# A memset on GpSimd ahead of every indirect transfer of the layers and the message pass

## The edit

One memset of 128 x 128 float32 zeros on GpSimd stands ahead of each indirect gather of the layers and each indirect scatter of the message pass. It writes to `rows_out`, which no engine uses in these stages. A new semaphore counts the memsets, and each group of five waits until those of all groups before it are done.

```diff
+        paused = psem("paused")
...
+        pause = rows_out[:, :].rearrange("p k t d -> p (k t d)")[:, 0:C * P].rearrange("p (c d) -> p c d", c=C)
...
                         for s in range(SLOTS - 1 if kept else SLOTS):
                             n = i * SLOTS + s
+                            made = i * (SLOTS - 1) + s if kept else n
                             pool.wait_ge(idx_ready[s], i * 16 + 16)
                             at_least(pool, sums_made, n - SLOTS + 1)
+                            at_least(pool, paused, made * C)
                             nc.gpsimd.sem_inc(pool_go, 1)
                             for c in range(C):
+                                nc.gpsimd.memset(pause[:, c, :], 0.0).then_inc(paused, 1)
                                 nc.gpsimd.indirect_dma_start(
                                     out=rows[:, s, c, :], out_offset=None, in_=htab,
...
                             pool.wait_ge(slots_ready[s], i * 16 + 16)
                             pool.wait_ge(msg_ready, i * SLOTS + s + 1)
+                            at_least(pool, paused, (i * SLOTS + s) * C)
                             nc.gpsimd.sem_inc(pool_go, 1)
                             for c in range(C):
+                                nc.gpsimd.memset(pause[:, c, :], 0.0).then_inc(paused, 1)
                                 nc.gpsimd.indirect_dma_start(
                                     out=bucketed, in_=msgs[:, s, c, :], in_offset=None,
```

## The computation

```python
def rgcn_layer(x, src, dst, et, Wr, Wroot, b):        # three layers, relu between them
    xW = jnp.einsum('nd,rdh->rnh', x, Wr)
    m = xW[et, src]
    seg = dst * R + et
    counts = jax.ops.segment_sum(jnp.ones((m.shape[0],)), seg, num_segments=N * R)
    m = m * (1.0 / jnp.maximum(counts, 1.0))[seg][:, None]
    return jax.ops.segment_sum(m, dst, num_segments=N) + x @ Wroot + b

def message(x, i, j, rbf, Wf1, bf1, Wf2, bf2, Wl, bl, gamma, beta):   # i = src, j = dst
    f_ij = silu(rbf @ Wf1.T + bf1) @ Wf2.T + bf2
    msg = f_ij * (x @ Wl.T + bl)[j]
    agg = jax.ops.segment_sum(msg, i, num_segments=x.shape[0])
    return layernorm(x + agg) * gamma + beta

h = relu(layernorm(x));  x = x + layers(h, src, dst, edge_type)
h = relu(layernorm(x));  x = x + message(h, src, dst, edge_attr, ...)
```

## Where the time went without the edit

| what | value |
|---|---|
| time, median of 3 runs | 18628.48 us |
| profiled execution, its own time | 18641.76 us |
| its span in the trace | 18640.0 us |
| GpSimd (POOL) busy | 12923.7 us, 69% of the span, 12542 instructions |
| TensorE (PE) busy | 11742.5 us, 63% |
| VectorE (DVE) busy | 8224.5 us, 44% |
| ScalarE (ACT) busy | 1585.8 us, 9% |
| mean granted TensorE clock | 0.696 of full speed |
| GpSimd's DMA queue | 403680 packets, 430.74 MB, 12.0% of 16 engines' span |

### Its profile

How to read it: one execution, slowest core, us unless ns; L and a number is a source line. 1 busy time by engine, 2 the same in 40 slices (tenths; PEclk the granted TensorE clock), 3 DMA queues, 4 the chain that set the end, 5 groups by cost and what they waited for, 6 DMA issues and landing times. The chain is left out here.

```text
span 18640.0 us, 357274 instructions
## 1 busy us (share of the span) xinstructions
PE 11742.5 (63%) x104679; PEld 9853.7 (53%) x104679; DVE 8224.5 (44%) x16136; ACT 1585.8 (9%) x5062; POOL 12923.7 (69%) x12542
## 2 busy tenths in 40 slices
PE   3325556556666666666477777777766666666698
PEld 1225555555455555555355655555645454545497
DVE  4643333333344444444366666666621111111198
ACT  0000000000000000000000000000012222222200
POOL 2757777777677777777377777777747777777700
PEclk5557776776666666666677777777766766666699
DMA  2333333333222222222322222222223333333354
GB/s 58 51 75 77 76 76 77 76 77 75 59 61 62 62 62 61 61 62 62 107 59 59 59 60 59 60 59 59 58 68 83 83 83 83 83 83 83 80 142 120
DMA packets 2198880, 1352.46 MB, mean 73 GB/s; under 512 B 1420962, under 2 KB 1994995, under 8 KB 2196181
## 3 DMA queue, kind: packets, MB, share of 16 engines
q1 hardware_dynamic: 1705121, 920.42, 19.0%
q0 software_dynamic: 403680, 430.74, 12.0%
q10 hardware_dynamic: 90000, 0.36, 0.3%
HBM read 1158.73 MB, written 194.43 MB: 73 GB/s over the span
## 5 line engine op out<-in xcount | busy, mean ns | idle before, releaser
L760 POOL DMA_INDIRECT rows<-h_table,idx_ring x8750 | 9231.9, 1055 | 2834.8 <-issue 2587.2
L777 PE MATMUL ps<-xn,rows 128*64 128x96 f32 x37500 | 2959.7, 328 | 4480.1 <-DMA rows<-h_table,idx_ring 4478.9
L777 PEld LDWEIGHTS ps<-xn,rows 128*64 128x64 f32 x37500 | 2506.2, 192 | 4743.8 <-issue 4088.3
L1037 POOL DMA_INDIRECT bucketed<-xn,slot_ring x3125 | 3035.4, 971 | 1130.4 <-issue 915.9
L896 DVE TENSOR_TENSOR loc_or_attr<-ps,norm 128x480 f32<-128x480 f32 x1875 | 1232.9, 658 | 5730.2 <-PE ps L777 5427.8
L786 PE MATMUL ps<-wpair,loc_or_attr 128*60 128x64 f32 x30000 | 3149.4, 288 | 1.3 <-ACT nodes_sb L860 1.2
L786 PEld LDWEIGHTS ps<-wpair,loc_or_attr 128*60 128x60 f32 x30000 | 3075.8, 199 | 2.0 <-issue 1.7
L884 DVE TENSOR_TENSOR xn<-iota,key 128x960 f32<-128x960 f32 x1875 | 2148.9, 1146 | 10.1 <-PEq L288 9.6
L1164 DVE TENSOR_TENSOR xn<-ps,rows 128x320 f32<-128x320 f32 x625 | 307.4, 492 | 3274.3 <-PE ps L1083 3256.9
L1052 PE MATMUL ps<-ident,loc_or_attr 128*128 128x128 f32 x1875 | 441.7, 360 | 1426.3 <-DMA loc_or_attr<-in_edge_attr_dram 1426.3
L860 ACT COPY nodes_sb<-ps 60x64 f32<-60x64 f32 x1875 | 386.4, 206 | 11124.8 <-PE ps L786 10968.7
(11 more groups left out here) (208 smaller groups left out, 10392.4 us busy)
## 6 DMA issues: line engine op xcount, KB each, us to landing
norm<-norms_table SPq DMA_DIRECT2D x3750, 120.0 KB
rows<-h_table,idx_ring POOLq DMA_INDIRECT x9375
loc_or_attr<-bucketed SPq DMA_DIRECT2D x726, 162.5 KB, 2.2
loc_or_attr<-in_edge_attr_dram SPq DMA_DIRECT2D x625, 160.0 KB
xn<-in_dst_dram SPq DMA_DIRECT2D x625, 96.0 KB
bucketed<-xn,slot_ring POOLq DMA_INDIRECT x3125
xn<-in_dst_dram SPq DMA_DIRECT2D x625, 64.0 KB
idx_ring<-idx SPq DMA_DIRECT2D x1750, 2.5 KB
```

Of the source, the lines that this page charges most:

```text
L760: nc.gpsimd.indirect_dma_start(out=rows[:, s, c, :], out_offset=None, in_=htab, in_offset=bass.IndirectOffsetOnAxis(ap=idx_ring[:, s, c:c ...
L777: ins = nc.tensor.matmul(ps[h * D:(h + 1) * D, at:at + HALF], rows[:, s, c, :], hot[:, s, c, h * HALF:(h + 1) * HALF], start=True, stop=True)
L1037: nc.gpsimd.indirect_dma_start(out=bucketed, in_=msgs[:, s, c, :], in_offset=None, out_offset=bass.IndirectOffsetOnAxis(ap=slot_ring[:, s, ...
```

## Timing with the edit

Change in run time: +7.5%.

| | before | after |
|---|---|---|
| time, median | 18640.08 us (18619.78 to 18657.59, 8 runs) | 20048.48 us (19994.24 to 20078.47, 8 runs) |
| ratio | 1 | 1.0755, 95% interval 1.0741 to 1.0768 |
| span of the profiled execution | 18640.0 us | 20085.9 us |
| GpSimd busy | 12923.7 us | 16025.5 us |
| TensorE, VectorE busy | 11742.5, 8224.5 us | 12099.0, 8241.2 us |

The account below looks back on a forecast made before the run. The prediction took GpSimd's queue of indirect transfers to bound the layers and message pass. To 18628 us it added 2020 us, 0.17 us exposed for each of 11875 memsets, giving about 20650 us, between 18850 and 21700 us.

Parts of the forecast that it names:

- GpSimd's queue bounds these stages, and what is added lengthens the end one for one: Three layers and message pass: GpSimd's indirect transfers, a period of 1.25 to 1.27 us each, set the end; additions lengthen it fully.
- A memset of 128 values takes 0.22 us, estimated between a memset of one value and an iota of 193: Each added GpSimd memset: 0.22 us, from rows of 0.10 us and 0.28 us; 2610 us if all 11875 are added.
- The wait on the new semaphore costs nothing: Layers and message pass: the wait asks for memsets ahead of a finished transfer in the same queue, so nothing was added.
- 0.17 us of each memset is exposed, 0.05 us hidden, together 2020 us: Before each of 11875 transfers: part of the 0.30 us space takes up some memset; 0.17 us each remains, 2020 us.
- The strongest way to the other side: Memsets fit inside the 0.30 us; spacing trims half of the layer gathers' 1006 us excess: 18130 us; faster 0.14, within 0.2% 0.10.
- 1006 us of excess: Layer gathers: 8750 transfers at 1055 ns against the usual 940 ns; half won would give about 18130 us, none 18628 us.

## Review

### Why the direction was right and the size too large

The main cause, shown: GpSimd issues the indirect transfers of the layers and the message pass without a break and sets their time, and a memset of 128 values makes the space between two of them 0.38 us in place of 0.30 us. That cost is regular: 986 us, 0.083 us at each of 11875 places (0.079 us of space, the rest longer transfers). It was measured between the kernels with and without the memsets, both with one input of VectorE's one-hot moved from SBUF to PSUM, so that the one-hot no longer stretched any transfer. The one-hot is a VectorE instruction of 1.15 us, once per group of five transfers of the layers, with both inputs in SBUF. The other roughly 420 us of the 1408 us are not the memsets' own time: a transfer that starts while the one-hot runs ends only 0.82 us after it, and at the new spacing the transfers meet more of the one-hot.

- **GpSimd's queue bounds these stages, and what is added lengthens the end one for one.** Right. In GpSimd's rows the memsets took 2636 us, 1660 us of that where it had stood idle, and the transfers took 494 us more: 1470 us together, where the span grew by 1446 us. TensorE's wait for gathered rows went from 4478.9 to 5394.6 us.
- **A memset of 128 values takes 0.22 us, estimated between a memset of one value and an iota of 193.** Right: 221 ns in the layers, 225 ns in the message pass.
- **The wait on the new semaphore costs nothing.** Right. With the memsets replaced by bare increments of that semaphore the ratio was 1.0004 (0.9994 to 1.0014).
- **0.17 us of each memset is exposed, 0.05 us hidden, together 2020 us.** This is the step that was mis-sized. The memset hides far better: it starts as the transfer before it ends, and the next transfer starts 0.17 us after the memset, so 218 + 165 - 305 = 78 ns are exposed and 0.14 us hidden. The regular part was 986 us, half of what was forecast. With memsets of one value (0.12 us) the kernel lost nothing: ratio 1.0 (0.9991 to 1.001). With the one-hot's input in PSUM, memsets of 176 values (0.26 us) took 436 us more than memsets of 128 values, 0.037 us at each place for 0.04 us of memset, so what is longer than the hidden part is added in full or nearly so.
- **The strongest way to the other side: the memset hides, and the spacing trims the transfers that take longer than usual, up to 500 us.** Only 0.14 us of a memset hide, all of it only when it is short. The trimming came out with the other sign: the gathers took 9698.0 us in place of 9231.9 us. They shrank in the third layer alone (3395.0 to 3320.7 us), while the first two grew by 260 and 281 us. The prediction read 1006 us of excess in the mean of the gathers but did not ask what made it. The timeline had the answer: the long transfers are those that start while VectorE's one-hot, or another instruction with both inputs in SBUF, runs. With the one-hot's row of numbers read from PSUM, the kernel before took 0.9644 of its time, and the changed kernel 1.0178 in place of 1.0755 of it.

So the total of 1408 us came out 30% under the forecast 2020 us because two misses partly cancel: the regular part was 1034 us smaller, and about 420 us of stretched transfers, which no term of the sum stood for, came on top. That the total came as near as it did is in part luck; the direction is not. Without the stretching the time would have been about 18640 + 986 = 19630 us.

On the stretching the Trainium skill, "SBUF — State Buffer", section "Who interferes with whom", says that a VectorE instruction with two SBUF inputs contends with a GpSimd instruction that reads SBUF and not with one that only writes it. The traces agree: the gathers, whose rows name the indices in SBUF as an input (`idx_ring`), ended 0.82 us after the one-hot when they started in it, and no longer did once one input was in PSUM. The memsets, which only write, took 221 ns on average when they started inside the one-hot (801 of the changed kernel's) and 222 ns elsewhere. The section also holds, as an inference, that `tensor_tensor` does not stall descriptor generation. The indirect transfers of these runs were stretched by one all the same, and the measurement decides; whether it is their reading of the indices that waits was not shown.

### What to carry to other kernels

Before pricing an instruction put into a saturated GpSimd queue, look at the space between its neighbours: here 0.30 us stood between two indirect transfers, and 0.14 us of a memset was free in it. Then ask what the new spacing does to collisions with VectorE; a mean well above the median (1055 against 945 ns) hints that they are there, and the timeline of both engines shows with what. Where indirect transfers bound a stage, try moving one input of a VectorE instruction that runs beside them from SBUF to PSUM: it took 3.56% off this kernel, and none of the spacings tried here took anything off.

### What the runs showed of the hardware

- Between two indirect transfers in GpSimd's queue lie 0.30 us even when their waits were met long before. A memset starts with no such space behind a transfer; from its end to the next transfer it is 0.17 us (128 and 176 values) or 0.19 us (one value). The space does not fall under 0.30 us: around memsets of one value it was 305 ns whether they took 0.11 or 0.20 us.
- A memset on GpSimd took 0.12 us for one value, 0.22 us for 128 and 0.26 us for 176 values per partition. The memsets of one value recorded with 0.20 us lay in the message pass and started while VectorE ran L1156 (a comparison of 128x384 int32 with a scalar).
- An indirect gather of 128 rows that starts while VectorE runs an instruction with two SBUF inputs ends 0.82 us after that instruction. So do most that started less than 0.1 us ahead of it: in the kernel before 45 gathers started so, with a mean of 1890 ns, while the 377 that started 0.15 to 0.4 us ahead had a mean of 944 ns. Of the changed kernel's transfers 1728 started inside the one-hot, with a mean of 1592 ns against 951 ns of an undisturbed one.
- The median gather took 950 to 953 ns behind a memset of 128 or 176 values, 944 ns behind one of one value, and 944 to 947 ns with none ahead of it. The cause stays open.
